# A decoder layer with routed experts: the order of the up products' forms, of weight pieces and tables, of late query jobs, and six unread products

**Profile.** One profiled execution on the slowest core, in us unless ns is written; L12 is line 12 of the kernel. 1 busy time (PEld: TensorE's weight loads), 2 busy tenths in 40 slices (PEclk: granted clock), 3 DMA queues, 4 the chain that ended last, 5 costly groups with the idle time before them and its releaser, 6 DMA issues.

```text
span 1489.5 us, 22294 instructions
## 1 busy us (share of the span) xinstructions
PE 1432.6 (96%) x7496; PEld 1212.7 (81%) x7497; DVE 654.9 (44%) x1451; ACT 615.4 (41%) x1036; POOL 381.4 (26%) x374
## 2 busy tenths in 40 slices
PE   6999999999977979999999999999999999999997
PEld 5768887788865878888989888899889888898886
DVE  7535666568887553211633521155323331253111
ACT  5534554358766543222523521255423422253222
POOL 4202232227665522102103111021202112021111
PEclk9999999999996999999999999999999999999999
DMA  9310221218557565112523422155414322052112
GB/s 205 66 56 29 85 96 46 85 59 227 128 127 214 141 186 142 14 28 29 154 85 84 113 86 41 14 155 172 116 44 106 84 85 42 7 142 63 20 36 28
DMA packets 82211, 135.58 MB, mean 91 GB/s; under 512 B 32594, under 2 KB 32722, under 8 KB 81140
## 3 DMA queue, kind: packets, MB, share of 16 engines
q1 hardware_dynamic: 64532, 97.67, 23.1%
q0 software_dynamic: 17632, 37.30, 12.9%
HBM read 94.42 MB, written 40.53 MB: 91 GB/s over the span
## 4 chain that ended last, share of the span: by engine, by line
PE 86%; DVE 4%; POOL 3%; ACT 3%; issue 3%; DMA 2%; SPq 0%; DVEq 0%; POOLq 0%; ACTq 0%
PE pg L1060 16%; PE pg L1061 16%; PE pg L1062 16%; PE pj L1060 9%; PE pj L1062 9%; PE pj L1061 9%; PE pt L1462 2%; PE pg L1327 1%; PE pj L1299 1%; PE pg L1265 1%; POOL slot_table L641 1%; PE pt L1081 1%; DMA out_rows<-ost,etab 1%; PE pt L1211 1%; POOL qT L613 1%
## 5 line engine op out<-in xcount | busy, mean ns | idle before, releaser
L1060 PE MATMUL pg<-xe_hi,w_hi 128*128 128x512 f32 (+2 forms) x1152 | 402.6, 349 | 10.2 <-issue 7.0
L1061 PE MATMUL pg<-xe_lo,w_hi 128*128 128x512 f32 (+2 forms) x1152 | 401.8, 349 | 0.0
L1062 PE MATMUL pg<-xe_hi,w_lo 128*128 128x512 f32 (+2 forms) x1152 | 401.8, 349 | 0.0
L2012 DVE TENSOR_TENSOR hp<-gl,pg 128x512 f32<-128x512 f32 x136 | 93.5, 687 | 576.9 <-ACT gl L1031 573.0
L741 POOL DMA_INDIRECT out_rows<-ost,etab x62 | 98.5, 1589 | 731.5 <-ACT ost L1015 358.3
L1060 PEld LDWEIGHTS pg<-xe_hi,w_hi 128*128 128x128 f32 x1152 | 219.4, 190 | 36.0 <-issue 7.2
L1061 PEld LDWEIGHTS pg<-xe_lo,w_hi 128*128 128x128 f32 x1152 | 219.4, 190 | 25.0
L1062 PEld LDWEIGHTS pg<-xe_hi,w_lo 128*128 128x128 f32 x1152 | 219.3, 190 | 24.9
L1031 ACT ACTIVATE gl<-pg 128x512 f32<-128x512 f32 x136 | 81.3, 598 | 368.5 <-PE pg L1062 364.0
L1060 PE MATMUL pj<-w_hi,hg_hi 128*128 128x512 f32 x448 | 177.1, 395 | 0.0
L1062 PE MATMUL pj<-w_hi,hg_lo 128*128 128x512 f32 x448 | 174.5, 390 | 0.0
(11 more groups left out here) (267 smaller groups left out, 2048.0 us busy)
## 6 DMA issues: line engine op xcount, KB each, us to landing
stage<-w SPq DMA_DIRECT2D x96, 512.0 KB
xr<-x SPq DMA_DIRECT2D x8, 1024.0 KB, 8.3
out_rows<-xr SPq DMA_DIRECT2D x8, 1024.0 KB, 7.0
x_rows<-xn SPq DMA_DIRECT2D x8, 1024.0 KB
x_in<-x SPq DMA_DIRECT2D x7, 1024.0 KB, 5.4
x_rows<-zrow POOLq DMA_DIRECT2D x1, 2304.0 KB
late_xT<-xT_hi SPq DMA_DIRECT2D x2, 1024.0 KB, 3.9
late_xT<-xT_lo SPq DMA_DIRECT2D x2, 1024.0 KB, 6.0
```

Of the source, the lines that this page charges most:

```text
L1060: nc.tensor.matmul(o, lh, rh, start=start, stop=False)
L1061: nc.tensor.matmul(o, lh, rl, start=False, stop=False)
L1062: return nc.tensor.matmul(o, ll, rh, start=False, stop=stop)
L2012: v.tensor_tensor(hp[j % 2][:], gl[j % 2][:], pg[:, 2 + j % 2, :], ALU.mult).then_inc(s_hp, 1)
```

**Starting point.**

| what | value |
|---|---|
| median of 3 runs | 1502.33 us (1500.69 to 1502.77) |
| the profiled execution's own time | 1491.59 us |
| its span | 1489.5 us |
| granted TensorE clock, mean | 0.988 |
| TensorE busy | 1432.6 us (96%) |
| VectorE, ScalarE, GpSimd busy | 654.9, 615.4, 381.4 us |
| chain that ended last | TensorE 86%, VectorE 4%, GpSimd 3%, ScalarE 3%, issue 3%, DMA 2% |
| idle of TensorE ahead of all 1152 up products of line 1060 | 10.2 us, of which 7.0 us "issue" |
| idle of TensorE ahead of the turns of the exponentials (line 1307) | 28.3 us at 8 places |

**Task.**

```python
x = x + linear_attention(layernorm(x))              # 2 x 2048 rows, 512 wide, 8 heads, feature map elu + 1
x = x + cross_attention(layernorm(x), ctx, mask)    # 77 keys a batch; scores normalised over the keys, then softmax
h = layernorm(x)
top_v, top_i = top_k(h @ Wg.T, 2);  gates = softmax(top_v)
# every expert takes its first 1280 rows; 8 experts, inner width 1024
y = (gelu(h_e @ W1_inp) * (h_e @ W1_gate)) @ W2
x = x + sum over the two experts of a row of gate * y
```

**Patch.** Five things are done. The up products' two-tile form is laid down first in the loop, ahead of the four-tile and the three-tile form. SyncE sends the last two weight pieces of expert 0 ahead of its first table, and the first two pieces of each further expert ahead of that expert's table. In the last period TensorE makes six products that nobody reads, ahead of the turn of the exponentials. The 16 late query jobs are laid over periods -1 to 5 in place of -1 to 4: one fewer in periods 0 and 1, one more in period 4, one in period 5; the second reload of spilled rows moves with them, from group 1 to group 2. GpSimd makes the sum of a job of place 1 behind the first three scatters of the next period.

```diff
-LATE_AT = {(-1, 0): [0], (-1, 1): [1], (0, 0): [2], (0, 1): [3], (0, 2): [4], (1, 0): [5], (1, 1): [6],
-           (1, 2): [7], (2, 0): [8], (2, 1): [9], (2, 2): [10], (3, 0): [11], (3, 1): [12], (3, 2): [13],
-           (4, 0): [14], (4, 1): [15]}
+LATE_AT = {(-1, 0): [0], (-1, 1): [1], (0, 0): [2], (0, 1): [3], (1, 0): [4], (1, 1): [5], (2, 0): [6],
+           (2, 1): [7], (2, 2): [8], (3, 0): [9], (3, 1): [10], (3, 2): [11], (4, 0): [12], (4, 1): [13],
+           (4, 2): [14], (5, 0): [15]}
+
+RELOAD_AT = [0, 2]
...
                 for q in range(2):
-                    if g == q:
+                    if g == RELOAD_AT[q]:
...
+            first_pieces(range(STG + 6, WP))
             sp.wait_ge(s_scat, 16 + 16 * TI * TOPK * GROUPS)
             sp.dma_start(etab_next[:], table_t[:, SOON_TILES:SOON_TILES + ET]).then_inc(s_etab, 16)
-            first_pieces(range(STG + 6, WP))
...
             with sp.Fori(1, EX) as e:
-                sp.wait_ge(s_etc, e)
-                sp.dma_start(etab_next[:], table_t[:, bass.ds(e * ET + SOON_TILES, ET)]).then_inc(s_etab, 16)
                 for s in range(WP):
+                    if s == STG // 2:
+                        sp.wait_ge(s_etc, e)
+                        sp.dma_start(etab_next[:], table_t[:, bass.ds(e * ET + SOON_TILES, ET)]).then_inc(s_etab, 16)
                     sp.wait_ge(s_w_lo, e * WP + s - STG + 1)
...
                 if g >= 1:
-                    scatter(g - 1, range(0, TI * TOPK - 2))
+
+                    scatter(g - 1, range(0, TI * TOPK // 2 - 1))
+                    late_q(late(g - 1, 1))
+                    scatter(g - 1, range(TI * TOPK // 2 - 1, TI * TOPK - 2))
                 late_q(late(g - 1, 2))
...
-                late_q(late(g, 1))
             scatter(GROUPS - 1, range(TI * TOPK // 2, TI * TOPK))
...
                 more_groups = g + 1 < GROUPS
+                if not more_groups:
+
+                    pe.wait_ge(s_posev, g)
+                    for _ in range(6):
+                        mm(pj[1][:], ident[:], wqk[:].rearrange("p k c -> p (k c)")[:, 0:512], start=True, stop=True)
                 at_e = turn_exp(g)
...
-                    with pe.If(left > 3 * P):
-                        up(4)
+                    with pe.If(left < 2 * P + 1):
+                        up(2)
                     with pe.Else():
-                        with pe.If(left > 2 * P):
+                        with pe.If(left > 3 * P):
+                            up(4)
+                        with pe.Else():
                             up(3)
-                        with pe.Else():
-                            up(2)
```

**Estimate beforehand.** The prediction took TensorE to bound the kernel, with gains only where it idles between the late periods and the loop's first pass. Its terms, 4.5 + 5.5 + 2.5 - 1 = 11.5 us, gave 1491 us, range 1483 to 1499.

**After the run.** New time over old: 0.996, so close to no change.

| | before | after |
|---|---|---|
| median of 7 runs | 1500.69 us (1498.74 to 1505.71) | 1495.11 us (1489.62 to 1497.77) |
| ratio, 95% interval | | 0.996 (0.9945 to 0.9975) |
| profiled execution | 1491.59 us | 1493.58 us |
| TensorE busy | 1432.6 us | 1435.8 us |

The change makes the kernel 0.4% faster. The profiled execution of the kernel before took 1491.59 us, less than any of the seven that it was timed by, so the gain does not show between the two traces (spans 1489.5 and 1491.5 us); traces of neighbouring kernels, taken with the experiments, show more of what other executions lose.

The account below looks back on a forecast made before the run.

Parts of the forecast that it names:

- The step on the late jobs: Periods: two late jobs of 2.8 us each move from stretches where TensorE is full to ones where it idles; 2.5 us gained.
- The step on the loop's entry: Experts' loop, first up products: 5.4 us of issue is code behind two longer forms; two-tile form first gains 4.5 us.
- The step on the clock: Last period: six unread products fill TensorE's idle and keep the clock from falling; 5.5 us gained.
- The step on the table: Expert 0's first table, now sent behind two weight pieces: 1 us lost.

**Why the forecast had the way right and most of its terms wrong.**

The kernel was forecast at 1491 us, 11.5 us faster than 1502.33, and came out at 1495.11 against 1500.69: faster by 5.6 us, about half of the sum. That it came out this near is luck. The two terms that made up 10 of the 11.5 us gave nothing when each was tried alone, and the step that brought the gain had no term.

**The main cause is the order on GpSimd.** Before, GpSimd took the sum of a late query job of the period's end (a query projection put off into the periods) first, and stood 3.9 us at it, six times, until ScalarE had the job's features ready; the scatters of the routing table stood behind. With only this order changed, three scatters ahead of the sum, the kernel took 1495.54 us against 1502.16, ratio 0.9947 (0.9928 to 0.9967). The whole change without its late part had 0.9987 (0.9967 to 1.0008). The forecast gave this order no term: GpSimd is busy for 26% of the span and no row of the sum named it.

How a wait on GpSimd reaches the end is read from the traces. VectorE writes the next group's table rows over those that the scatters read, so it waits until the last group's scatters have landed. With the sum first (here the kernel that differs from before by the six unread products alone), the chain and VectorE's waits of the periods show it:

```profile
413.99 0.99 POOL slot_table L641
415.28 9.15 DMA slot_table<-pack,dest
...
425.73 0.70 DVE kf L1764
426.56 3.80 PE pg L1265 x16
```

```profile
DVE dest L1881 <- DMA slot_table<-pack,dest: 4.0, 3, 2.0
```

The last scatter lands 9.15 us after its issue, VectorE stands 1.6 us, its next results come late, and TensorE, which already waits for ScalarE and VectorE in this period, idles on for 1.88 us. Then the clock falls, to 0.78 and 0.54 as means of 10 us:

```profile
420.00:430.00 10.00, 6.76 (x32) 5.74 (x31) 6.42 (x34) 7.71 (x16) 5.48 (x7) 0.78 0.21 54
430.00:440.00 10.00, 10.00 (x33) 7.13 (x33) 6.72 (x35) 4.14 (x10) 7.00 (x8) 0.54 0.40 102
```

With the new order alone VectorE waited for scatters 0.8 us in all eight periods, and the clock was 1.00 in both stretches:

```profile
DVE dest L1878 <- DMA slot_table<-pack,dest: 0.8, 1, 0.8
```

```profile
420.00:430.00 10.00, 8.36 (x58) 7.06 (x57) 9.02 (x46) 6.83 (x14) 6.87 (x8) 1.00 0.23 42
430.00:440.00 10.00, 9.52 (x76) 7.36 (x75) 8.44 (x46) 7.61 (x20) 7.38 (x9) 1.00 0.56 153
```

The turns of the exponentials mark the eight periods. From the first to the last of them 163.0 us pass with the sum first and 153.6 us with the scatters first (durations min/median/max in ns, first and last start):

```profile
L1307 PE MATMUL pt<-ident,sc x32: 271/273/494, 311.1 to 474.1; 128*77 128x128 f32 x32
```

```profile
L1309 PE MATMUL pt<-ident,sc x32: 271/273/498, 313.1 to 466.7; 128*77 128x128 f32 x32
```

The eleven traces, one execution each, lean the same way. Four with the new order have 153.6 to 157.2 us, mean 156.0; seven with the old one 155.5 to 169.4, mean 161.9. The difference of 5.9 us is as large as the gain, though the two groups touch. VectorE's waits for scatters go with it in all but one: 0 to 2.0 us with the new order, 3.3 to 4.4 us in five traces with the old one, whose periods take 160.2 to 163.8 us. The shortest of the seven, 155.5, is the profile that the forecast rested on, and VectorE waited there 1.0 us only, so it held little of this loss. The exception is the longest, 169.4 us, with the late jobs and the reload moved and the old order kept: VectorE waited 0.8 us for scatters, and stood 1.85 and 4.95 us for something that the trace does not name. The two, in this order:

```profile
DVE dest L1876 <- DMA slot_table<-pack,dest: 1.0, 2, 0.8
```

```profile
DVE dest L1878 <- DMA slot_table<-pack,dest: 0.8, 2, 0.5
```

That the order on GpSimd makes the gain is shown by the run with this edit alone. That it acts by the scatters' landing, and by no other way, was not isolated; the chain and VectorE's waits speak for it.

**The step on the late jobs was near in size when tried alone, but is no clear part of the gain.** It counted 2.5 us for taking two jobs of 2.8 us from periods in which TensorE is full. The whole late part alone, places and GpSimd's order, had ratio 0.9953 (0.9940 to 0.9967), 7 us. The places alone had 0.9979 (0.9960 to 0.9998), some 3 us, about the size that was forecast; but GpSimd's order alone does as well as both, so the two do not plainly add up; the intervals leave room for some 2 us of the places within the whole. Two unread jobs put where the moved ones go left the time as it was, 1.0005 (0.9990 to 1.0020). So the moved jobs do not pay by keeping TensorE busy there, and the step's own reason, that they cost nothing where TensorE idles, is not refuted.

**The step on the loop's entry failed.** It took the 7.00 us of issue ahead of the first two-tile pass for code behind two longer forms, and counted 4.5 us. With the form alone moved, the issue was 2.7 us, so the reading of the idle was right, but the kernel took 1504.86 us against 1502.30, ratio 1.0022. Another 2.9 us of issue appeared at the end of the pass, where TensorE now jumps over the longer forms, and 7.1 us of waiting inside it (2.2 before), since the pass also needs ScalarE, which stood 8.76 us (3.79 before) at the next expert's first weight piece. An entry that comes sooner only meets that piece sooner. By these idles 4.3 us were given back and 7.8 lost, 3.5 us more in all, near the 2.6 us between the two times.

The transfers of kind instruction move with the idle. From 10 us ahead of the entry to 5 us behind it, one of the two instruction queues carried three or four (16 KB each) in every one of the eight traces with the two-tile form last, and none in the three with it first; there three or four came in the 30 us after, one to three in the others. Which engine they serve, the profile does not say. The Trainium skill, "Runtime: NRT & Kernel Launch", section "Instruction fetch mechanics", says that a taken branch to code that is not yet fetched stalls the engine until a DMA has fetched it. The traces agree as far as they show it: these transfers stand at the entry where the long idle of issue does, 7.00 us before.

**The step on the clock failed.** Six unread products were to keep the clock up through the last period, for 5.5 us. Alone they left the time as it was, ratio 1.0001 (0.9988 to 1.0014). The clock stayed up while TensorE would have idled, and fell some 6 us later, as far as before: with the whole change 0.93 for 0.63 from 460 to 470 us, and 0.50 from 470 to 480 us in both profiles. With the products alone, the turn of the last exponentials came 1.9 us nearer to the first up products behind it (11.9 us for 13.8). But from there to the first of the same tiles' last products 1.7 us more passed, and among those last products TensorE waited 3.9 us for a weight piece's low part, 2.2 before.

**The step on the table was small, and its sign is open.** The first table behind two weight pieces was to cost 1 us. After the change GpSimd did wait longer for it, 12.20 for 8.33 us, and TensorE 2.4 us for the first rows. But pieces ahead of tables alone, for expert 0 and in the loop, had ratio 0.9985 (0.9967 to 1.0004): most likely 2 us less, but no change at all lies within the interval too.

Tried alone, the form, the unread products, the late part and the pieces sum to about -6 us (3 + 0 - 7 - 2), and the whole change measured -5.6.

**What to carry to other kernels.**

On an engine that works through its list in order, look at what stands behind a wait: a helper at 26% load held back scatters that others had to see landed, and three instructions put ahead of the wait were worth 0.5%. Before a stall is priced, ask what the same stretch waits for next; a jump that is moved, and a start that only meets a later wait, give nothing. And set the profiled execution's time against the timed ones: where it is faster than all of them, the loss that other executions have may not be in that trace.

**What was not expected of the hardware.**

A short wait of VectorE, in a period in which TensorE has little to do, can stand ahead of a long loss: in the trace with the unread products alone 1.6 us of it ended at 424.5 us, the clock fell within 2 us, and the next 10 us passed at nearly half speed (0.54). Not every such wait does it: of ten waits of 1.1 to 3.2 us for scatters, in five traces with the old order, the clock fell within 3.1 us behind three. In this kernel, raising the clock while TensorE only waits brought no time: 13.7 us at the low clock for 20.5, ratio 1.0001. The last of eight scatters landed 9.15 us after its issue began, though the issue took 0.96 us. ScalarE's three idles of 6.57, 2.13 and 2.24 us at the loop's entry after the change stay unexplained.
